# Small operands of a merge in PSUM, a first expert layer in fp32, and another order of routing, sums and idle matmuls

**Trace summary.** One profiled execution on the slowest core, in us unless ns is written; L12 is line 12 of the kernel. 1 busy time (PEld: TensorE's weight loads), 2 busy tenths in 40 slices (PEclk: granted clock), 3 DMA queues, 4 the chain that ended last, 5 costly groups with the idle time before them and its releaser, 6 DMA issues.

```text
span 593.7 us, 11171 instructions
## 1 busy us (share of the span) xinstructions
PE 557.0 (94%) x3915; PEld 499.2 (84%) x3915; DVE 475.1 (80%) x903; ACT 280.3 (47%) x527; POOL 257.1 (43%) x234
## 2 busy tenths in 40 slices
PE   9899999999999999999999999999988889989994
PEld 8889899989998998999889888988866667766763
DVE  3797978888798878889887989788787996847575
ACT  6675355546444553554464454634432032444441
POOL 2755304143233605262543347152887621748122
PEclk9999999999999999999999999999999779989988
DMA  8910000100100110110012001214440000000001
GB/s 304 356 55 1 1 18 3 44 1 27 53 0 0 35 62 0 44 63 7 0 53 79 0 12 41 88 27 137 149 167 1 2 0 1 0 2 1 0 20 53
DMA packets 16569, 28.31 MB, mean 48 GB/s; under 512 B 1426, under 2 KB 11034, under 8 KB 16546
## 3 DMA queue, kind: packets, MB, share of 16 engines
q1 hardware_dynamic: 16546, 28.02, 13.8%
HBM read 22.38 MB, written 5.64 MB: 47 GB/s over the span
## 4 chain that ended last, share of the span: by engine, by line
PE 65%; DVE 19%; issue 10%; POOL 4%; ACT 2%; DVEq 1%; POOLq 0%; ACTq 0%
PE pu L306 5%; PE pu L308 5%; PE pu L307 5%; PE pg L306 4%; PE acc L306 4%; DVE state L1051 4%; POOL state L530 4%; PE pg L308 4%; PE pg L307 4%; PE acc L307 4%; PE acc L308 4%; DVE h_lo L1006 3%; PE r L1888 3%; PE acc L1888 3%; PE r L1636 2%
## 5 line engine op out<-in xcount | busy, mean ns | idle before, releaser
L1021 DVE SCALAR_TENSOR_TENSOR hidden<-hidden,coef,pu 128x512 f32<-128x512 f32 x144 | 106.2, 741 | 59.9 <-PE pu L308 34.5
L820 ACT ACTIVATE hidden<-pg 128x512 f32<-128x512 f32 x144 | 85.3, 598 | 118.0 <-PE pg L308 109.7
L1006 DVE TENSOR_TENSOR h_lo<-hidden,h_hi 128x512 fp32r<-128x512 f32 x134 | 124.8, 933 | 0.9
L530 POOL TENSOR_TENSOR state<-state,qT 128x512 f32<-128x512 f32 x31 | 42.5, 1369 | 130.5 <-DVE state L1051 130.5
L733 ACT ACTIVATE h_hi<-hidden 128x512 fp32r<-128x512 f32 x120 | 75.2, 626 | 42.0 <-DVE hidden L1021 42.0
L306 PE MATMUL pg<-x_hi,w_hi 128*128 (+1 forms) x270 | 81.2, 301 | 0.0
L306 PE MATMUL acc<-h_hi,w_hi 128*128 128x256 f32 x268 | 78.9, 295 | 1.4 <-DVE h_lo L1006 1.4
L306 PE MATMUL pu<-x_hi,w_hi 128*128 (+1 forms) x270 | 77.9, 288 | 0.5 <-DVE hidden L1021 0.5
L307 PE MATMUL pu<-x_lo,w_hi 128*128 (+1 forms) x270 | 76.3, 283 | 0.0
L308 PE MATMUL pu<-x_hi,w_lo 128*128 (+1 forms) x270 | 76.3, 283 | 0.0
L308 PE MATMUL pg<-x_hi,w_lo 128*128 (+1 forms) x270 | 76.3, 282 | 0.0
(11 more groups left out here) (294 smaller groups left out, 1269.7 us busy)
## 6 DMA issues: line engine op xcount, KB each, us to landing
qkvp_scratch<-stage SPq DMA_DIRECT2D x7, 512.0 KB, 2.6
att<-qkvp_scratch SPq DMA_DIRECT2D x2, 1536.0 KB, 7.4
w_raw_third<-experts SPq DMA_DIRECT2D x2, 768.0 KB, 5.8
w_raw_fourth<-experts SPq DMA_DIRECT2D x2, 768.0 KB, 6.5
w_raw<-experts SPq DMA_DIRECT2D x2, 768.0 KB, 6.3
kq<-qkvp_scratch SPq DMA_DIRECT2D x2, 768.0 KB, 5.1
kq<-qkvp_scratch SPq DMA_DIRECT2D x2, 640.0 KB, 4.2
x_sb<-xT SPq DMA_DIRECT2D x9, 128.0 KB, 2.6
```

Source lines behind the costliest of these rows:

```text
L530: nc.gpsimd.tensor_tensor(s, s, qT[:, :].unsqueeze(1).broadcast_to((P, 2, T)), ALU.mult).then_inc(qs_done, 1)
L820: nc.scalar.activation(hidden[:, s:s + 2 * T], pg[n % 2][:, :], ACT.Silu).then_inc(silu_done, 1)
L1006: vec.tensor_tensor(h_lo[:, s:s + 2 * T], hidden[:, s:s + 2 * T], h_hi[:, s:s + 2 * T].bitcast(F32), ALU.subtract).then_inc(lo_done, 1)
L1021: vec.scalar_tensor_tensor(out=hidden[:, s:s + 2 * T], in0=hidden[:, s:s + 2 * T], scalar=coef[:, bass.ds(b * NE + n // 2, 1)], in1=pu[n % ...
```

**Timings so far.**

| what | value |
|---|---|
| median of 3 runs | 596.85 us (596.5 to 597.86) |
| the profiled execution's own time | 595.5 us |
| its span | 593.7 us |
| busy PE, DVE, ACT, POOL | 94%, 80%, 47%, 43% |
| granted TensorE clock, 460 to 475 us | 0.77 |
| granted TensorE clock, 475 to 491 us | 0.79 |
| granted TensorE clock, 491 to 523 us | 1.00 |
| granted TensorE clock, 523 to 545 us | 0.92 |

**Reference program.**

```python
x = x + retention(cond_experts(x))             # eight batches of 256 tokens
y = pooled_attention(x)                        # per batch
# encoder layer over y: 16 heads of 8, sequence axis = the 8 batches
scores = einsum('tbhd,sbhd->bhts', q, k) * scale
ctx = einsum('bhts,sbhd->tbhd', softmax(scores), v)
h = layernorm(y + ctx @ out_w.T + out_b)
probs = softmax(h @ router_w.T + router_b)
assign = max(top_k(probs, 2).indices)
for e in range(8):                             # dense over experts, then selected
    he = gelu(h @ w1[e].T + b1[e], approximate=False)
    out = where(assign == e, he @ w2[e].T + b2[e], out)
x = x + layernorm(h + out)
```

**Patch.** The counts for the last batch, the merge's running sum, last score, gap and inverse go to columns of a PSUM bank; the merge takes the exponents from one gap instead of a maximum and two subtractions. A copy of the last row's q and k is made in PSUM for VectorE's score products. The first expert layer is one fp32 matmul in place of three split ones, so the copies and subtractions that made its parts go. VectorE's third softmax moves behind `attention_out(1)`, its exponential behind the last expert of group 0, and so a second load of the gelu table follows. Group 1's three turned sums stand behind expert 0, its projection in expert 1, its h and router behind experts 4 and 5; group 2's sums and projection move into group 1. GpSimd makes three of group 2's four sums instead of two, after the routing of group 0. Counts of idle matmuls change.

```diff
-        POOL_VALUES = [[], [], [1, 3], [1, 3]]
+        POOL_VALUES = [[], [], [1, 2, 3], [1, 3]]
...
-        both, m_new, l_old = merge[:, 0:2 * NH], merge[:, 2 * NH:3 * NH], merge[:, 3 * NH:4 * NH]
+        both = merge[:, 0:2 * NH]
+        cnt_last, l_old, s_last, m_gap, inverse = (pg[1][:, k * NH:(k + 1) * NH] for k in range(5))
+        own_row = r0[:, 0:2 * P]
...
-        BETWEEN = {(0, 0): [("turn_value", 0)], (0, 1): [("turn_value", 1), ("turn_value", 2), ("turn_values", 1)],
-                   (0, 6): [("turn_h", 1)],
-                   (0, 7): [("router", 1), ("turn_values", 2), ("expert", 1), ("project", 2), ("turn_onehot", 1)],
-                   (1, 3): [("turn_h", 2)], (1, 4): [("router", 2)], (1, 6): [("expert", 2)],
+        BETWEEN = {(0, 0): [("turn_value", 0), ("turn_value", 1), ("turn_value", 2), ("turn_values", 1)],
+                   (0, 4): [("turn_h", 1)], (0, 5): [("router", 1)],
+                   (0, 7): [("exp", 3), ("expert", 1), ("fill", 5), ("turn_onehot", 1), ("fill", 3)],
+                   (1, 0): [("turn_values", 2)], (1, 1): [("project", 2)],
+                   (1, 4): [("turn_h", 2)], (1, 5): [("router", 2)], (1, 6): [("expert", 2)],
...
-        PROJECT_INSIDE = {(0, 2): 1}
+        PROJECT_INSIDE = {(0, 1): 1}
...
+            if j == 0 and b == LAST:
+                in1 = own_row[:, own:own + P]
...
-            pool.wait_ge(w1_hi_done, 1)
-            nc.gpsimd.tensor_tensor(w1_lo[:, :], w1_raw[:, :], w1_hi[:, :].bitcast(F32), ALU.subtract).then_inc(w1_lo_done, 1)
...
+            pool.wait_ge(onehot_done, 1)
             scale_h(0)
...
-                st(vec.tensor_reduce(both[:, NH:2 * NH], kq[:, 0:GC].rearrange("p (a d) -> p a d", d=DH), AX.X, ALU.add))
-                st(vec.tensor_tensor(m_new, both[:, 0:NH], both[:, NH:2 * NH], ALU.max))
-                both3 = both.rearrange("p (k a) -> p k a", k=2)
-                st(vec.tensor_tensor(both3, both3, m_new.unsqueeze(1).broadcast_to((P, 2, NH)), ALU.subtract))
+                st(vec.tensor_reduce(s_last, kq[:, 0:GC].rearrange("p (a d) -> p a d", d=DH), AX.X, ALU.add))
+                st(vec.tensor_tensor(m_gap, m_old, s_last, ALU.subtract))
+                st(vec.tensor_scalar(of_old, m_gap, 0.0, None, ALU.min))
+                st(vec.tensor_scalar(of_last, m_gap, 0.0, -1.0, ALU.max, ALU.mult))
...
+                vec.scalar_tensor_tensor(out=own_row, in0=r1[:, 0:2 * P], scalar=rn[:, JT:JT + 1],
+                                         in1=row_bc[:, R_INB:R_INB + 2 * P], op0=ALU.mult, op1=ALU.add).then_inc(own_done, 1)
...
                     if last and n == 12:
                         old_values(1)
+                        old_values(2)
                     if last and n == 14:
-                        old_values(2)
                         old_values(3)
...
             s2 = softmax(2)
-            s3 = softmax(3)
-            h_low_part(0)
             route(0)
             softmax_norm(1, *s1)
             values(1)
             softmax_norm(2, *s2)
-            values(2, [0])
             attention_out(1)
-            values(2, [2])
-            h_low_part(1)
+            s3 = softmax(3)
+            values(2)
             route(1)
-            attention_out(2)
             take_sum(0)
             softmax_norm(3, *s3)
-            h_low_part(2)
+            attention_out(2)
             route(2)
...
-                split_matmul(pe, pu[n % 2][:, :], w1_hi[:, c], w1_lo[:, c], hT_hi[:, own], hT_lo[:, own], True, False)
+                mmul(pu[n % 2][:, :], w1_raw[:, c], hT[:, own], start=True, stop=False)
...
-            keep_busy(11)
+            keep_busy(15)
             turn_merged()
-            keep_busy(2)
+            keep_busy(3)
             project_out(0)
             keep_busy(22)
             turn_h(0)
-            keep_busy(5)
+            keep_busy(4)
             router(0)
-            keep_busy(4)
-            pe.wait_ge(w1_lo_done, 1)
+            pe.wait_ge(ld_f, 64)
             expert_in(0, 0)
             keep_busy(10)
             turn_onehot(0)
-            keep_busy(2)
+            keep_busy(3)
```

More of the change, by code:

```diff
@@ L183, in build @@
         w1_raw = sb("w1_raw", E * P)
-        w1_hi = sb("w1_hi", E * P, F32R)
-        w1_lo = sb("w1_lo", E * P, F32R)
         w2_sb = sb("w2_sb", E * P)
@@ L193, in build @@
         hn = sb("hn", GROUPS * GC)
-        merge = sb("merge", 4 * GT * H)
+        merge = sb("merge", 2 * GT * H)
         assert place["at"] <= weights_end, (place["at"], weights_end)
@@ L212, in build @@
         hT = sb("hT", 2 * GC)
-        hT_hi = sb("hT_hi", 2 * GC, F32R)
-        hT_lo = sb("hT_lo", 2 * GC, F32R)
+        place["at"] += 4 * GC * 4
         he = sb("he", 2 * GC)
@@ L266, in build @@
         ld_f, ld_x2, ld_att = sem("ld_f"), sem("ld_x2"), [sem(f"ld_att{j}") for j in range(JT)]
-        x2_kept, w1_hi_done, w1_lo_done = sem("x2_kept"), sem("w1_hi_done"), sem("w1_lo_done")
+        x2_kept = sem("x2_kept")
         turned_prod, last_mean = sem("turned_prod"), sem("last_mean")
-        old_step, old_exp, old_prod, old_ready, merge_step, merge_exp, share_done = (
-            sem(n) for n in ("old_step", "old_exp", "old_prod", "old_ready", "merge_step", "merge_exp", "share_done"))
+        old_step, old_exp, old_prod, old_ready, merge_step, merge_exp, share_done, own_done = (
+            sem(n) for n in ("old_step", "old_exp", "old_prod", "old_ready", "merge_step", "merge_exp", "share_done", "own_done"))
         ld_kq, early_step, early_done = sem("ld_kq"), sem("early_step"), sem("early_done")
@@ L276, in build @@
         atT_ready, ctx_done, proj_ready, y_done = sem("atT_ready"), sem("ctx_done"), sem("proj_ready"), sem("y_done")
-        stat_step, dev1_done, normal1_done, normal1_dve, h_step, hT_ready, hT_done, hT_hi_done, hT_lo_done = (
-            sem(n) for n in ("stat_step", "dev1_done", "normal1_done", "normal1_dve", "h_step", "hT_ready", "hT_done",
-                             "hT_hi_done", "hT_lo_done"))
+        stat_step, dev1_done, normal1_done, normal1_dve, h_step, hT_ready, hT_done = (
+            sem(n) for n in ("stat_step", "dev1_done", "normal1_done", "normal1_dve", "h_step", "hT_ready", "hT_done"))
         logit_ready, route_step, onehot_done = sem("logit_ready"), sem("route_step"), sem("onehot_done")
@@ L783, in chain @@
                                              scale=g[:, j:j + 1]).then_inc(rstd_step, 1)
[L785 to L789, removed]
                 if n == 13:
@@ L870, in merge_exponentials @@
             def merge_exponentials():
-                act.wait_ge(merge_step, 4)
+                act.wait_ge(merge_step, 5)
                 nc.scalar.activation(both, both, ACT.Exp, scale=HEAD_SCALE).then_inc(merge_exp, 1)
@@ L893, in h_copy @@
                 c = slice((g % 2) * GC, (g % 2 + 1) * GC)
-                for dst, done in ((hT, hT_done), (hT_hi, hT_hi_done)):
-                    nc.scalar.activation(dst[:, c], r1[:, :], ACT.Identity, bias=col[:, C_BT1:C_BT1 + 1],
-                                         scale=col[:, C_G1:C_G1 + 1]).then_inc(done, 1)
+                nc.scalar.activation(hT[:, c], r1[:, :], ACT.Identity, bias=col[:, C_BT1:C_BT1 + 1],
+                                     scale=col[:, C_G1:C_G1 + 1]).then_inc(hT_done, 1)
             def normal_z(g):
@@ L929, in _ @@
             softmax_exp(2)
-            softmax_exp(3)
             gelu_table()
@@ L946, in _ @@
                             onehot_copy(to)
+                        if what == "exp":
+                            softmax_exp(to)
+                            gelu_table()
                     if (g, e) in NORMAL_Z:
@@ L1141, in chain @@
                     dve.wait_ge(mask_now_done, b)
-                    vec.tensor_scalar(cnt_now[:, :], cnt[:, bass.ds(pb * JT, JT)], 1.0, None,
-                                      ALU.mult).then_inc(cnt_done, 1)
+                    if not last:
+                        vec.tensor_scalar(cnt_now[:, :], cnt[:, bass.ds(pb * JT, JT)], 1.0, None,
+                                          ALU.mult).then_inc(cnt_done, 1)
                     for j in range(JT):
@@ L1153, in chain @@
                     st = stepper(rn_step, pb * 2)
-                    st(vec.tensor_tensor(rn[:, 0:JT], ssum[:, :], cnt_now[:, :], ALU.mult))
+                    st(vec.tensor_tensor(rn[:, 0:JT], ssum[:, :], cnt_last[:, 0:JT] if last else cnt_now[:, :], ALU.mult))
                     st(vec.reciprocal(rn[:, JT:2 * JT], rn[:, 0:JT]))
@@ L1219, in merge_last @@
                 st(vec.tensor_tensor(p3, q4, row[:, P:2 * P].unsqueeze(1).broadcast_to((P, GT, P)), ALU.mult))
-                st(vec.tensor_reduce(both[:, NH:2 * NH], kq[:, 0:GC].rearrange("p (a d) -> p a d", d=DH), AX.X, ALU.add))
-                st(vec.tensor_tensor(m_new, both[:, 0:NH], both[:, NH:2 * NH], ALU.max))
-                both3 = both.rearrange("p (k a) -> p k a", k=2)
```

(38 more changed lines are left out.)

**Effect.** Change in run time: -1.1%.

The changed kernel took 589.95 us (median of 4 executions, 588.42 to 590.93) and the kernel before 597.36 us on the same chip; the ratio is 0.9885, with a 95% interval of 0.9857 to 0.9914. That is 7.4 us, or between 5.1 and 8.5 us by the interval. The profiled execution took 589.12 us, with a span of 587.3 us.

A forecast was written before the change was run, and what follows sets the result against it. In the last 140 us TensorE was held bound by what it is handed: the merge, first routing, group 1's routing. Gains of 5 + 5 + 2 = 12, less 1, from 596.85 us; predicted 585.5 us, range 580.5 to 591.

The forecast's parts named there:

- the merge: Before the experts: three small VectorE operations regain about 1.9 us each, merged values turn at full clock; about 5 us together.
- the first routing: Ahead of group 0's experts: without low part, third softmax and their wait, TensorE stays warm, one-hot comes earlier; about 5 us.
- group 1's routing: In group 0: earlier projection and routing, fills keep the clock, against two table loads and 1.4 us moved; about 2 us net.
- The fp32 layer is a wash: In each expert's first layer: one fp32 matmul takes 0.87 us, the same as three split passes to the mask.
- The sums of group 2's stretch: In group 2: VectorE's two sums may now come about 1 us too late.
- The strongest way to a slower time: Across 32 experts: fp32 matmuls cost 0.2 us more each and lost clock halves group 0; some 605 us, slower 0.03.

**Why the prediction was right in direction and 4.45 us too low.**

The prediction put the time at 585.5 us, in a range of 580.5 to 591; measured were 589.95 against 597.36. It summed 5 us for the merge, 5 for the first routing and 2 for group 1's routing, less 1 for later waits. From 596.85 that gives 585.85, so the figure named lies 0.35 us below its own sum.

The main cause of the measured gain is that group 0's one-hot comes 11.0 us earlier, and that the gain is then kept because TensorE's clock holds behind the one-hots of groups 0 and 1. Counted from the start of the last batch's chain (VectorE's subtraction for v), group 0's one-hot is turned after 47.4 us instead of 58.4: 5.8 us come from the merge and 5.2 from the first routing. With the operands of the merge back in SBUF the changed kernel took 593.66 us, 3.7 us more. With the order of before put back it took 598.55 us, 8.6 us more, and the granted clock was 0.60 and 0.66 in the stretches behind the two one-hots; with 18 idle matmuls added to that same kernel the clock there was 1.00 and the time 589.16 us. So the new order, or the old order with its gaps filled, comes to the same within the intervals (0.9857 to 0.9914 and 0.9824 to 0.9900 of before). Whether idle matmuls alone would do as much in the kernel before, no run shows. Against the gain stands the fp32 layer, 5 us by the trace: with the three split matmuls put back the changed kernel took 586.16 us, 3.8 us less, though these two intervals overlap.

Step by step:

- The merge, 5 us: the size holds (5.8 us from the chain's start to group 0's residual sum), the mechanism in the main. The long small operations fell from about 2.1 and 2.5 us to 0.23 and 0.55. The place of the operands is 4.1 us of the 5.8 by the trace and 3.7 us by the time. With the operands back in SBUF the slow ones began within 0.3 us of a GpSimd product's start; the sum of 64 elements ended with it (2.10 beside 2.11 us), the score product 0.4 us after it. In the kernel before it was the same, where the prediction had all end with it. The Trainium skill, page "SBUF — State Buffer", section "SBUF: two separate sides", says that VectorE and GpSimd share a port pair under an exclusive lock, so that a VectorE operation with two SBUF inputs and a GpSimd one that reads SBUF block each other; the trace agrees, the 64-element sum taking 2.10 us with all operands in SBUF and 0.23 us with one input and the result in PSUM, beside a GpSimd product both times. Two details came otherwise. The operation on the counts lost its 1.9 us by its earlier place in VectorE's list: with the counts in SBUF, at that place, it took 0.31 us. And the full clock for the turn of the merged values gave nothing by itself: with the fp32 layer alone in the kernel before, TensorE turned them in 2.05 instead of 3.78 us, and the residual sum still came 42.1 us after the chain's start, as before. VectorE's list was the limit there, so the third slow operation lay on the path, which the prediction had left to the first two.
- The first routing, 5 us: held. From the residual sum to the one-hot's turn it took 489.36 - 473.03 = 16.3 us before and 479.55 - 468.47 = 11.1 after. With VectorE's third softmax put back ahead of the routing 1.45 us of this were lost, and with the subtraction for the split layer's low part put back 0.7; and in the trace of before the one-hot was made at 486.60 and waited 2.8 us behind the idle matmuls at half clock.
- Group 1's routing, 2 us net: about right. From one one-hot to the next 31.15 us became 29.41, a gain of 1.7 us although eight experts there had each become 0.16 us dearer (1.3 us); the moved turn and projection cost 1.3 us later, which the step had already meant to count. So it is 1.7 us net, when the dearer experts are counted below. The two later table loads cost nothing visible there: the kernel with the third softmax put back, which has not got them, also took 29.41 us.
- "The fp32 layer is a wash" is the step that failed. It compared the 0.87 us from the start of the first split matmul to the mask with 0.87 us worked out for an fp32 matmul. But that first start lies over the end of the second layer before it; on the chain of waits the three split matmuls took 0.23 + 0.23 + 0.24 = 0.70 us. The fp32 matmul took 0.86, as worked out. The difference, 0.16 us, comes once per expert, 32 times: 5 us. The trace of before had it: the period of an expert, 2.10 us, less mask and second layer (0.32 and 1.09 us) leaves 0.7. The Trainium skill, page "FP8 and Floating Point Precision", section "TensorE Precision Notes", counts four passes through the array for true fp32; the trace agrees roughly, 0.86 us beside 0.23 for one split matmul.
- The sums of group 2's stretch that might come 1 us late, the 1 us taken off: in the changed kernel's profiled execution TensorE took them at 538.40 without a wait, but only because its clock had fallen just ahead of them (a second layer's eight matmuls took 2.08 instead of 1.16 us). In two other kernels with the same work in group 2, in whose profiled executions the clock held there (the third softmax put back, and the operands back in SBUF), TensorE waited 0.67 and 0.69 us for them. So this step was about right.

Added up, 5.8 + 5.2 + 1.7 - 5.1 = 7.6 us, which is what the two profiled executions show from the chain's start to the end (162.8 and 155.2 us); what this sum leaves out, the later falls of the clock in both traces, about cancels. The forecast's range held by 1 us, with a term of 5 us put at nothing.

The strongest way to a slower time, fp32 matmuls dearer by 0.2 us each, was close in its size (0.16) and right in kind: alone in the kernel before, the fp32 layer took 601.31 us against 596.64. Its other half, a clock lost in group 0, did not come in the changed kernel.

**What to carry to other kernels.**

Cost a replaced matmul on the pipelined engine from the period of the loop it stands in, or from the chain, never from start to start across a neighbour; 0.16 us is invisible in one row and 5 us in thirty-two. Before reordering work to fill a gap of TensorE, fill the gap with matmuls that nobody reads and time that: here 18 of them gave back 9.4 us by the medians, as much as the new order. A tiny VectorE operation that takes microseconds should be looked up in GpSimd's timeline; here a sum of 64 elements fell from 2.10 to 0.23 us with one input and its result in PSUM.

**What the runs showed that was not expected.**

The same kernel's time goes with its mean granted clock from one execution to another. With the third softmax ahead of the first routing, ten executions ran at 0.981 to 0.995, and 0.995 went with 588.05 us or less, 0.983 or less with 592.64 us or more. A gap of 1.60 us ahead of the one-hot cost no clock in its profiled execution, and one of 2.09 us did in another kernel's; but the length of a gap does not decide it. A wait of 2.89 us for the merged values was followed by a turn at full clock (2.05 us, the fp32 layer alone in the kernel before) and one of 2.60 us by a slow turn (3.18 us, the operands back in SBUF). The waits of 0.68 and 0.18 us at group 2's start preceded a fall in the changed kernel and none with the operands in SBUF or the third softmax early. What decides it these runs do not show. So a kernel with such gaps can spread over 6 us and more (586.74 to 594.68) with the same instructions, and one profiled execution does not show which of them fell.
